# GpSimd writes both copies of normalised q, and two TensorE steps move to later heads

### What does this kernel compute?

```python
xn = ln(x, g_norm)
q = (xn @ Wq).reshape(b, n, 16, 64).transpose(0, 2, 1, 3)
k, v = split(xn @ Wkv)                  # 64 columns each, null key and value put in front
q = l2norm(q) * q_scale
k = l2norm(k) * k_scale
sim = jnp.einsum('bhid,bjd->bhij', q, k) * 8.0 + attn_bias   # relative positions, from a small MLP
sim = jnp.where(causal, neg, sim); sim = jnp.where(m, sim, neg)
attn = jax.nn.softmax(sim, axis=-1)
out = jnp.einsum('bhij,bjd->bhid', attn, v)
return x + ln(out @ Wout, g_out)
```

### Which lines change?

VectorE no longer writes its copy of q. GpSimd's multiplication writes both copies in one instruction, with the operand broadcast over a new axis of two; the second semaphore is gone. The key and value projection goes from head 3 to head 4. The transpose of the null probabilities goes from head 3 in bank m1 to head 6 in bank m0, and what waits for it moves to the first matmul of the second half of q.

```diff
-    X_AT, KV_AT, NULL_AT, KT_AT = 1, 3, 3, 11
+    X_AT, KV_AT, NULL_AT, KT_AT = 1, 4, 6, 11
...
                 if h == NULL_AT and down:
                     need(pe, null_p_done, 4 * O + 4)
-                    if up:
-                        need(pe, xTl_ready, U + 1)
-                    else:
-                        need(pe, z_done, O)
-                    nc.tensor.transpose(m1[0:96, 2 * P:3 * P], null_p[:, oj % 2].rearrange("p a h -> p (a h)"), ident[:]).then_inc(null_pT_made, 1)
+                    need(pe, qTl_ready, min(4 * U, 4 * TILES))
+                    nc.tensor.transpose(m0[0:96, 0:P], null_p[:, oj % 2].rearrange("p a h -> p (a h)"), ident[:]).then_inc(null_pT_made, 1)
...
                             if c == 0 and half:
                                 need(pe, qTl_ready, 4 * U)
+                                need(pe, null_pT_ready, U - 1)
                             elif c == 0:
                                 need(pe, kv_copied, U + 1)
-                                need(pe, null_pT_ready, U - 1)
...
                         need(pe, q_norm_done, 4 * V + i + 1)
-                        need(pe, q_norm_twice, 4 * V + i + 1)
...
                     need(act, null_pT_made, tile_of(ob, oj) + 1)
-                    if up:
-                        need(act, kv_made, U + 1)
                     need(act, out_made, tile_of(ob, oj))
-                    nc.scalar.activation(null_pT[:], m1[0:96, 2 * P:3 * P], ACT.Copy).then_inc(null_pT_hi, 1)
+                    nc.scalar.activation(null_pT[:], m0[0:96, 0:P], ACT.Copy).then_inc(null_pT_hi, 1)
...
                     need(dve, null_pT_hi, tile_of(ob, oj) + 1)
-                    if up:
-                        need(dve, kv_copied, U + 1)
-                    lo_half(nc.vector, null_pT[32:64, :], m1[32:64, 2 * P:3 * P], null_pT[32:64, :]).then_inc(null_pT_ready, 1)
+                    lo_half(nc.vector, null_pT[32:64, :], m0[32:64, 0:P], null_pT[32:64, :]).then_inc(null_pT_ready, 1)
...
-                for i in range(4):
-                    if h == NORM_AT[i] and real(b, j, NORM_TILE[i]):
-                        vb, vj = where(b, j, NORM_TILE[i])
-                        V = tile_of(vb, vj)
-                        need(dve, rnorm_done, 2 * V + i // 2 + 1)
-                        need(dve, qT_made, 4 * V + i - 1)
-                        slot = slice(4 * (i % 2), 4 * (i % 2) + 4)
-                        nc.vector.tensor_tensor(q_norm[:, slot, 0, :], q_raw[:, 4 * i * DH:4 * (i + 1) * DH].rearrange("p (a d) -> p a d", d=DH),
-                                                rnorm[:, vj % 2, 4 * i:4 * i + 4].unsqueeze(2).to_broadcast([P, 4, DH]), ALU.mult).then_inc(q_norm_done, 1)
...
                         slot = slice(4 * (i % 2), 4 * (i % 2) + 4)
-                        nc.gpsimd.tensor_tensor(q_norm[:, slot, 1, :], q_raw[:, 4 * i * DH:4 * (i + 1) * DH].rearrange("p (a d) -> p a d", d=DH),
-                                                rnorm[:, vj % 2, 4 * i:4 * i + 4].unsqueeze(2).to_broadcast([P, 4, DH]), ALU.mult).then_inc(q_norm_twice, 1)
+                        heads = q_raw[:, 4 * i * DH:4 * (i + 1) * DH].rearrange("p (a d) -> p a d", d=DH)
+                        nc.gpsimd.tensor_tensor(q_norm[:, slot, :, :], heads.unsqueeze(2).to_broadcast([P, 4, 2, DH]),
+                                                rnorm[:, vj % 2, 4 * i:4 * i + 4].unsqueeze(2).unsqueeze(3).to_broadcast([P, 4, 2, DH]),
+                                                ALU.mult).then_inc(q_norm_done, 1)
```

More of the change, by code:

```diff
@@ L132, in cond_attention_kernel @@
         k_hl_lo, k_norm2c_done, k_rnorm_done = sem("k_hl_lo"), sem("k_norm2c_done"), sem("k_rnorm_done")
-        q_norm_twice, oT_used = sem("q_norm_twice"), sem("oT_used")
+        oT_used = sem("oT_used")
         q_made, q_sq, norm2_done = ([sem(f"{n}{i}") for i in range(2)] for n in ("q_made", "q_sq", "norm2_done"))
@@ L512, in step @@
                         need(act, q_norm_done, 4 * U - 2 + 2 * half)
-                        need(act, q_norm_twice, 4 * U - 2 + 2 * half)
                         nc.scalar.activation(q_raw[:, half * HALF:(half + 1) * HALF], bank[:], ACT.Copy).then_inc(q_copied[half], 1)
```

### Where does the old version spend its time?

The page is one execution under the profiler, slowest core; times in us unless marked ns, Lnnn a source line. Parts: engine busy times, 40 slices in busy tenths (PEclk is TensorE's granted clock), DMA queues, the critical chain, the costliest instruction groups (busy, mean ns, idle before and its releaser), DMA issues.

```text
span 2226.1 us, 42723 instructions
## 1 busy us (share of the span) xinstructions
PE 2044.3 (92%) x12600; PEld 1569.7 (71%) x12600; DVE 1807.4 (81%) x5399; ACT 1337.6 (60%) x4101; POOL 1222.6 (55%) x1552
## 2 busy tenths in 40 slices
PE   4589999999999999999999999999999999999997
PEld 1267777777777777777777777777777777777775
DVE  6478788888878888887888888788888888888885
ACT  2156566666656666665666666666665666666663
POOL 0055565565565556556555656556565655655553
PEclk9789999999999999999999999999999999999999
DMA  4200000000000000000000000000000000000000
GB/s 134 92 1 21 11 20 21 15 17 20 21 11 20 19 13 21 20 11 21 20 12 20 21 20 11 21 20 12 20 21 20 11 21 20 12 20 21 13 14 15
DMA packets 28419, 48.80 MB, mean 22 GB/s; under 512 B 4368, under 2 KB 6928, under 8 KB 28192
## 3 DMA queue, kind: packets, MB, share of 16 engines
q1 hardware_dynamic: 28192, 46.07, 6.6%
HBM read 29.24 MB, written 16.82 MB: 21 GB/s over the span
## 4 chain that ended last, share of the span: by engine, by line
PE 68%; DVE 22%; issue 7%; DMA 1%; POOL 1%; SPq 1%; ACT 1%; DVEq 0%; POOLq 0%; ACTq 0%
PE bank L324 11%; PE bank L326 11%; PE bank L325 11%; PE bank L417 10%; PE bank L402 8%; PE bank L435 6%; DVE probs L736 5%; PE bank L436 5%; DVE q_l L221 3%; PE bank L377 3%; DVE q_norm L701 2%; DVE y L728 2%; DVE probs L661 2%; DVE xT_l L221 2%; DVE o_st L721 2%
## 5 line engine op out<-in xcount | busy, mean ns | idle before, releaser
L548 ACT ACTIVATE probs<-probs,neg_max 128x512 f32<-128x512 f32 (+3 forms) x1024 | 575.9, 562 | 580.1 <-DVE neg_max L736 566.5
L736 DVE CUSTOM_DVE_ANT_0 probs<-bank,bias,neg_null_s 128x512 f32<-128x512 f32 (+3 forms) x1024 | 557.0, 544 | 282.7 <-PE bank L436 273.9
L804 POOL TENSOR_TENSOR probs<-probs,rden 128x1024 f32<-128x1024 f32 (+3 forms) x512 | 645.1, 1281 | 0.0
L402 PE MATMUL bank<-ident,probs 128*128 128x128 f32 x2560 | 455.9, 276 | 22.0 <-ACT probs L489 13.1
L801 POOL TENSOR_TENSOR null_p<-null_e,rden 128x12 f32<-128x12 f32 x256 | 53.5, 209 | 694.9 <-DVE rden L752 694.8
L402 PEld LDWEIGHTS bank<-ident,probs 128*128 128x128 f32 x2560 | 316.0, 141 | 91.1 <-issue 52.6
L417 PE MATMUL bank<-probs,v 128*64 128x256 f32 x2560 | 334.2, 390 | 23.2 <-issue 23.1
L489 ACT ACTIVATE probs<-bank 128x512 f32<-128x512 f32 (+3 forms) x512 | 217.1, 424 | 186.0 <-PE bank L417 184.9
L435 PE MATMUL bank<-k_hl,q_hh 128*128 128x256 f32 (+2 forms) x768 | 297.6, 388 | 0.0
L417 PEld LDWEIGHTS bank<-probs,v 128*64 128x64 f32 x2560 | 166.3, 136 | 144.6 <-issue 92.8
L436 PE MATMUL bank<-k_hm,q_l 128*128 128x256 f32 (+2 forms) x768 | 260.0, 339 | 0.0
(11 more groups left out here) (135 smaller groups left out, 3871.6 us busy)
## 6 DMA issues: line engine op xcount, KB each, us to landing
x_in<-in_x SPq DMA_DIRECT2D x64, 256.0 KB, 2.9
out<-y SPq DMA_DIRECT2D x64, 256.0 KB, 3.2
probs<-bias_table SPq DMA_DIRECT2D x4, 1024.0 KB, 10.1
probs<-in_L_cond_Wq SPq DMA_DIRECT2D x1, 2048.0 KB, 13.9
probs<-in_L_cond_Wout SPq DMA_DIRECT2D x1, 2048.0 KB, 14.9
bias<-in_L_cond_w SPq DMA_DIRECT2D x1, 1024.0 KB, 9.0
mask_u<-in_mask_BxS_bf SPq DMA_DIRECT2D x16, 64.0 KB, 3.3
bias<-in_L_cond_b SPq DMA_DIRECT2D x2, 256.0 KB, 6.6
```

What stands on the lines that cost most here:

```text
L402: last = nc.tensor.transpose(pT_bank[hh % 2][:, k * P:(k + 1) * P], probs[:, hh, k * P:(k + 1) * P], ident[:])
L548: nc.scalar.activation(probs[:, e, 0:n], probs[:, e, 0:n], ACT.Exp, bias=neg_max[:, ej % 2, e:e + 1], scale=-1.0, accum_out=sums[:, ej % 2 ...
L736: nc.vector.tensor_tensor_reduce(out=probs[:, h, 0:n], in0=score_bank[(j * H + h) % SR][:, 0:n], in1=bias[:, h, S - n:S], scale=-1.0, scal ...
L804: nc.gpsimd.tensor_tensor(probs[:, lo:lo + 2, 0:n], probs[:, lo:lo + 2, 0:n], rden[:, qj % 2, lo:lo + 2].unsqueeze(2).to_broadcast([P, 2, ...
```

### How fast was the old version?

| | |
|---|---|
| time, median of 3 runs | 2231.18 us (2230.73 to 2231.86) |
| profiled execution, its own time | 2227.9 us |
| span of the profiled execution | 2226.1 us |
| TensorE matmul busy (PE) | 2044.3 us, 92% |
| VectorE busy (DVE) | 1807.4 us, 81% |
| ScalarE busy (ACT) | 1337.6 us, 60% |
| GpSimd busy (POOL) | 1222.6 us, 55% |
| granted TensorE clock, mean | 0.99 |

### What did the forecast say?

TensorE, 92% busy, bounds most of each tile, but VectorE bounds the stretch from head 13 to the next tile's head 4. Gain 45 + 5 - 16 = 34 us; predicted 2197 us, range 2170 to 2224 us.

### Faster or slower?

New time over old: 1.0428, so slower.

The changed kernel took 2326.22 us (median of 4 runs, 2324.14 to 2326.72), against 2231.05 us for the kernel before (median of 4): a ratio of 1.0428, 95% interval 1.0413 to 1.0442. The forecast was 2197 us, in a range of 2170 to 2224 us.

What follows compares the result with a forecast made beforehand.

Steps and rivals of the forecast that it cites:

- the moves of the two TensorE steps: TensorE passes the null transpose before x's low half is ready; not a second full gain, 5 us added.
- The wait for the low half of x: TensorE's wait at the null transpose, 38.5 us in 62 tiles; most of it gone once VectorE's queue is shorter.
- VectorE's queue: Line 701, normalisation of q, leaves VectorE: 201 us of its time, 2% of the chain, 33 to 56 us gain, 45 taken.
- late products: GpSimd's longer multiplication delays work behind the last tiles' wide probability products: 0.25 us for each of 64 tiles, 16 us lost.
- The product of 512 elements: Another GpSimd multiplication, of 512 elements, took 1.04 us; each call grows by about 0.45 us, 115 us in all.
- The one of 256 elements: GpSimd's own multiplication for q before the change, read as 0.61 us for 256 elements.
- The slow product of VectorE: VectorE's instruction running while GpSimd does the same multiplication is slow, 1.45 us in one case; its removal is in the 45 us.
- The rival that was named: Line 377's transposes wait for GpSimd in every tile, 0.45 us each: 29 us more, 2260 us; chance of slower 0.11.

### Why was the prediction wrong?

**The main cause of the 95 us is a wait that the change made.** The second half of q's projection, at head 8, now waits for the low half of the null transpose. VectorE makes that low half behind the reduction of the squares of q's first half, and TensorE stood 96.8 us in 62 tiles for it, against 2.8 us before. Between the two matmuls stands a chain: the end of the first half's projection, ScalarE's copy and square of it, VectorE's reduction, and only then the low half. With that one subtraction put first in VectorE's step, and nothing else changed, the kernel went from 2326.2 to 2230.0 us.

**The step that failed: the moves of the two TensorE steps were entered as 5 us of gain.** The prediction asked which wait the moves remove, and not where the moved wait lands or what stands ahead of its producer in the producer's own program. The moves without GpSimd's part made the kernel 143.9 us slower (2373.2 against 2229.3 us), and on top of GpSimd's part 133.9 us slower (2326.2 against 2192.3 us). Nearly all of it is the null transpose: moved alone it gave 2364.6 us.

**The wait for the low half of x was misjudged too.** The prediction held that most of its 38.5 us would go once VectorE's queue was shorter. With GpSimd's part alone it was still 37.8 us. It disappeared only with both moves. Then TensorE paid for it at head 4 elsewhere, also with the low half first: the transposes of the probabilities came before GpSimd had scaled them (12.6 us, 0 before), and waited 44.1 us instead of 13.1 for ScalarE's copies. In the trace the copy of that step begins right behind the weighted sum, which now runs after the projection. Putting the projection back to head 3 then made the kernel 13 us faster, 2217.1 us.

**GpSimd's part was right in mechanism and near in size.** The prediction took 45 us of gain from VectorE's queue less 16 us for late products, 29 us. Alone it measured 37.0 us, 2192.3 us: TensorE's idle time ahead of the weighted sum of v fell by 22.0 us, its wait for the low half of q by 12.5 us.

The single durations were read with mixed luck. The product of 512 elements took 1.04 us, as read from another instruction of that width. The one of 256 elements was read too short, 0.61 us from one case; its 256 calls averaged 0.71 us (182.2 us in all), so GpSimd's busy time for it rose by 85 us and not by 115. The slow product of VectorE, 1.45 us, was put down to GpSimd doing the same multiplication. The trace has GpSimd scaling probabilities there until 1127.81, and VectorE's product, begun at 1126.64, ended at 1128.09.

The cost of late products was overrated: TensorE waited 6.5 us for them, not 16. VectorE's products had cost 201.3 us busy, and no more than 37 to 47 us of that was worth time. The rival that was named, TensorE waiting for GpSimd's product in every tile, did not happen: 16 waits, 6.5 us, with GpSimd's part alone, and 16 waits, 5.5 us, in the changed kernel.

**The sum of the waits closes.** The span grew by 98.5 us. TensorE's idle time grew by 69.3 us: +94.0 for the null low half, +30.9 and +12.5 at the transposes of the probabilities (ScalarE, GpSimd), -38.5 for the low half of x, -22.1 for idle time ahead of the weighted sum that GpSimd's part alone removes as well, -7.7 at the transposes of q; that is 69.1 us.

The other 29.2 us are busy time. 20.3 us of it are there without the long wait too: the kernel with the null low half first is busy 2061.3 us, the one with GpSimd's part alone 2041.0 us, at mean clocks of 0.989 and 0.988, though the durations of its matmuls, added one by one, are no longer (4370.1 against 4371.8 us). What changed is that they overlap less. 14.5 us of it are at the first matmul of the second half of q: without a wait about half of its 0.47 us lies under the matmul before it, and behind a wait nothing does. GpSimd's part alone takes 3.3 us off. The remaining 12.2 us (2073.5 against 2061.3 us) come with the long wait, and here the durations themselves add up to more (4389.0 against 4370.1 us): part of the time the granted clock was lower.

In these windows of the changed kernel each line has the stretch, its length, the busy time and number of instructions of TensorE, its weight loads, VectorE, ScalarE and GpSimd, then the clock, the DMA share and GB/s:

```profile
1117.00:1118.00 1.00, 0.00 (x0) 0.03 (x1) 0.90 (x4) 0.11 (x2) 0.38 (x1) 1.00 0.00 0
1118.00:1119.00 1.00, 1.00 (x4) 0.83 (x5) 0.96 (x4) 0.58 (x3) 1.00 (x1) 0.97 0.00 0
1119.00:1122.00 3.00, 3.00 (x10) 1.62 (x8) 0.04 (x1) 0.11 (x2) 0.27 (x1) 0.50 0.00 0
1122.00:1124.00 2.00, 2.00 (x13) 1.44 (x10) 1.04 (x6) 1.21 (x5) 0.22 (x2) 0.91 0.00 0
```

TensorE had idled 1.83 us for the null low half up to 1118.00. From about 1119 its clock was 0.50, the lower of its two levels (1.2 instead of 2.4 GHz), for three microseconds of unbroken matmuls: the same 128x512 matmul took 0.63 us there and 0.40 us before and after. From 155 us after the start to 50 us before the end such a stretch came 7 times in this kernel, 12 times with the moves alone, 17 times with the null move alone, and never in the kernel before or in those where the null wait adds up to 14.3 us or less. (The kernel before has one in its last 50 us, at 2182 us.) All 36 began 0.1 to 1.4 us after the end of a wait of 1.70 to 2.09 us for the null low half, but most such waits had none behind them: in this kernel 7 of 62 did. The seven stretches add up to 24 us at half clock with TensorE busy throughout, an estimate of 12 us lost. The mean clock fell from 0.990 to 0.984. The Trainium skill, "TensorE: Matmul & The Clock Gate", section "What's actually happening", says that a gate sets the array's clock by how busy it has been recently, at one of two levels; the trace agrees, 0.50 and 1.00.

**What stays open.** With the null low half first and the projection at head 3, the null transpose at head 6 still cost 25 us against its old place. Most of it is the same wait, only short. In 62 of 64 tiles the first matmul of the second half of q still starts after the one before it has ended. TensorE idles 16.0 us ahead of it in all (the view of waits leaves out the shortest and lists 14.3 us in 32 tiles), against nothing with GpSimd's part alone, and 14.6 us more of its own time no longer overlap. These 30.6 us are partly made good elsewhere: in all, TensorE idles 10.5 us more and is busy 15.1 us more (2056.1 against 2041.0 us), with matmuls whose durations add up to 4366.9 against 4371.8 us. The wait can't simply be dropped: the projection overwrites the bank from which VectorE still reads the null rows. A place in PSUM that the projection does not overwrite was not tried, nor was an earlier null transpose in that bank.

### What carries over to other kernels?

Before moving a step to another place or bank, list what will wait for it there, and for each producer what stands ahead of it in the producer's own in-order program; if that work depends on the waiting engine's latest output, two halves that were pipelined over two banks become one chain. A wait removed at one place is a gain only if the engine doesn't meet the next producer at once: TensorE's 38 us for x turned into 12.6 us for scaled probabilities and 31 us more for copies. When a change has several parts, cost and run each alone: here one part gave -37 us and the other +144.

### What did the runs show that was not expected?

**A stall can cost twice.** A TensorE stall of 1.83 us was followed by three microseconds at half clock, as shown above, and this happened after 7 of the 62 waits. A matmul behind a wait also loses its overlap with the one ahead of it: 14.6 us in 62 tiles at the first matmul of the second half of q, with no change of clock, even where the wait itself is only 0.26 us on average.

**Some instructions of GpSimd hold up VectorE until they end, and a move shifts whom it hits.** From before to after, the normalisation of k, at head 9 now beside GpSimd's scaling, went from 352 to 1002 ns. The conversion of the mask (64x128, 48 times) went from 236 to 673 ns on average, in 32 of the 48 beside GpSimd's longer product for q. The timeline of the kernel with the null low half first, VectorE:

```profile
1111.32 1.18 DVE L675 SCALAR_TENSOR_TENSOR k_norm<-kv,rnorm,qk_scale 128x128 f32<-128x128 f32 x1
...
1116.59 0.93 DVE L684 TENSOR_SCALAR k_hm<-mask_u 64x128 fp32r<-64x128 uint8 x1
```

and GpSimd:

```profile
1110.87 2.94 POOL L786 TENSOR_TENSOR probs<-probs,rden 128x768 f32<-128x768 f32 x2
...
1116.39 1.04 POOL L796 TENSOR_TENSOR q_norm<-q_raw,rnorm 128x512 f32<-128x512 f32 x1
```

The first of the two scalings ends at about 1112.34 (half of 2.94 us) and VectorE's instruction at 1112.49; the product for q ends at 1117.43 and VectorE's at 1117.52. Each VectorE instruction ends just after the GpSimd one that began before it, 0.15 and 0.09 us after; in 62 of the 64 tiles the normalisation of k has this form. The Trainium skill, "SBUF — State Buffer", section "Who interferes with whom", says that whichever of the two engines starts first has a shared pair of ports for its whole instruction, where VectorE reads two inputs from SBUF while GpSimd reads there too, or runs in a two-port mode. These two cases agree. But not every instruction of GpSimd does this. In the kernel before, the same normalisation of k ran inside GpSimd's power for the norms, 128x8, and took 0.35 us in all 64 tiles. In 63 of them it began after GpSimd's instruction and ended 0.5 to 1.0 us before it:

```profile
1073.98 0.35 DVE L678 SCALAR_TENSOR_TENSOR k_norm<-kv,rnorm,qk_scale 128x128 f32<-128x128 f32 x1
```

```profile
1073.47 1.65 POOL L794 TENSOR_TENSOR rnorm<-norm2c,neg_half 128x8 f32<-128x8 f32 x1 [1.54 <-DVE norm2c L669]
```

By the rule it would have had to wait for the end of it, so here the measurement departs from the page, as far as the spans of GpSimd can be trusted. Moving the normalisation of k back by one step took its 41.5 us away again without changing the time (2230.6 against 2230.0 us): the slow instructions cost nothing here, where VectorE had idle time.
